# Alternating even and odd heads in the value products of a local attention, two banks taken together

**Trace summary.** One profiled execution on the slowest core, in us unless ns is written; L12 is line 12 of the kernel. 1 busy time (PEld: TensorE's weight loads), 2 busy tenths in 40 slices (PEclk: granted clock), 3 DMA queues, 4 the chain that ended last, 5 costly groups with the idle time before them and its releaser, 6 DMA issues.

```text
span 1701.5 us, 46108 instructions
## 1 busy us (share of the span) xinstructions
PE 1616.2 (95%) x19026; PEld 949.8 (56%) x19026; DVE 1504.9 (88%) x3035; ACT 1051.0 (62%) x1824; POOL 1155.3 (68%) x544
## 2 busy tenths in 40 slices
PE   2789999999999999999999999999999999999998
PEld 1555555565555555555555555555565555555556
DVE  5799999999999999999988999999897887987864
ACT  1556676585666665756657566566585676666653
POOL 1677867766778767777786777876664775756650
PEclk8899999999999999999999999999999999999999
DMA  4200102111001021010111100102101101101020
GB/s 121 50 18 10 25 2 53 26 40 26 17 10 50 5 50 38 2 25 14 41 26 40 26 17 10 50 5 50 38 2 26 25 27 25 29 12 25 2 50 26
DMA packets 74528, 48.33 MB, mean 28 GB/s; under 512 B 5936, under 2 KB 71632, under 8 KB 73552
## 3 DMA queue, kind: packets, MB, share of 16 engines
q1 hardware_dynamic: 74320, 45.38, 10.9%
HBM read 19.93 MB, written 1.05 MB: 12 GB/s over the span
## 4 chain that ended last, share of the span: by engine, by line
PE 75%; DVE 14%; POOL 4%; issue 4%; ACT 1%; DMA 1%; POOLq 0%; SPq 0%; DVEq 0%
PE banks L502 17%; PE banks L402 16%; PE banks L487 9%; PE banks L425 8%; PE banks L554 7%; PE banks L455 6%; PE banks L471 4%; PE banks L566 3%; DVE ss L1163 2%; DVE sm L1199 2%; DVE negm L1189 2%; POOL rot L1487 2%; POOL rot L1497 1%; DVE ms L1156 1%; DVE prob_sum L1209 1%
## 5 line engine op out<-in xcount | busy, mean ns | idle before, releaser
L1497 POOL TENSOR_TENSOR rot<-rot,ny 128x1024 f32<-128x1024 f32 x192 | 365.3, 1904 | 313.8 <-DVE ny L1019 307.0
L1487 POOL TENSOR_TENSOR rot<-rot,ms 128x1024 f32<-128x1024 f32 x192 | 453.9, 2366 | 15.0 <-DVE ms L1156 15.0
L402 PE MATMUL banks<-wqk,xsa 128*128 128x512 f32 x768 | 402.0, 616 | 16.9 <-DMA wqk<-in_wqks 14.8
L502 PE MATMUL banks<-yT,mh 128*128 128x512 f32 x736 | 331.8, 593 | 0.0
L834 ACT ACTIVATE yT<-banks 128x512 f32<-128x512 f32 x384 | 215.1, 594 | 149.5 <-PE banks L487 147.9
L789 ACT ACTIVATE sq<-banks 128x512 f32<-128x512 f32 x384 | 226.3, 597 | 128.2 <-PE banks L402 126.2
L1154 DVE TENSOR_TENSOR rot<-banks,tab 128x512 f32<-128x512 f32 x384 | 259.2, 675 | 27.7 <-ACT sq L789 27.2
L1507 POOL TENSOR_TENSOR pn<-sm,rinv 128x1024 f32<-128x1024 f32 x96 | 184.2, 1918 | 128.5 <-DVE rinv L1216 123.0
L1156 DVE TENSOR_TENSOR ms<-banks,tab 128x512 f32<-128x512 f32 x384 | 261.3, 680 | 0.3 <-POOL rot L1487 0.2
L425 PEld LDWEIGHTS banks<-consts,rot 128*128 128x128 f32 x1536 | 181.7, 143 | 131.0 <-issue 84.4
L1163 DVE TENSOR_REDUCE ss<-sq 128x16 f32<-128x1024 f32 x192 | 231.5, 1209 | 18.0 <-ACT sq L789 18.0
(11 more groups left out here) (132 smaller groups left out, 2007.5 us busy)
## 6 DMA issues: line engine op xcount, KB each, us to landing
x_win<-x_tok SPq DMA_DIRECT2D x144, 128.0 KB, 2.6
wqk<-in_wqks SPq DMA_DIRECT2D x6, 1024.0 KB, 5.1
wv_s<-in_wvt SPq DMA_DIRECT2D x6, 512.0 KB, 4.5
wo_s<-in_wo SPq DMA_DIRECT2D x6, 512.0 KB, 5.8
x_win<-x_tok SPq DMA_DIRECT2D x48, 64.0 KB, 2.1
x_win<-x_tok SPq DMA_DIRECT2D x48, 48.0 KB, 2.1
w_s<-in_w SPq DMA_DIRECT2D x6, 341.0 KB, 3.1
w_s<-in_w SPq DMA_DIRECT2D x6, 192.0 KB, 3.1
```

The lines of the kernel that those rows point to most:

```text
L402: mm(ps[:, (g * 4 + n) % 3, :], xsa[:, c:c + P], wqk[:, n * 512:(n + 1) * 512], start=True, stop=True).then_inc(S["qk_full"], 1)
L502: last = mm(ps[:, 7, :], mh[:, e, p, :], yT[:, e, p, :], start=(n == 0), stop=(n == 2 * PAIRS - 1))
L1487: g.tensor_tensor(rot[:, off % 2, heads, :], rot[:, off % 2, heads, :], ms[:, heads, :], ALU.add).then_inc(S["join_done"], 1)
L1497: g.tensor_tensor(rot[:, off % 2, heads, :], rot[:, off % 2, heads, :], ny[:, off % 2, heads].unsqueeze(2).to_broadcast([P, H, E]), ALU.mu ...
```

**Starting point.**

- time, median of 3 runs: 1704.7 us (1700.53 to 1706.19)
- profiled execution, own time: 1703.27 us
- its span: 1701.5 us
- PE (matmul) busy: 1616.2 us, 95%
- DVE busy: 1504.9 us, 88%
- POOL busy: 1155.3 us, 68%
- ACT busy: 1051.0 us, 62%
- chain that ended last: PE 75%, DVE 14%, POOL 4%, issue 4%
- share of L487 in that chain: 9%
- granted TensorE clock, mean: 0.99

**Task.**

```python
for i in range(6):                      # x: 4 x 512 x 128, 16 heads of 64
    x = attn_layer(shift_tokens(x), Wqkv[i], q_scale[i], k_scale[i], Wo[i]) + x
    x = ffn_layer(shift_tokens(x), ln_g[i], ln_b[i], W1[i], b1[i], W2[i], b2[i]) + x
# attn_layer: q, k l2-normed, scaled and rotated; windows of 32 queries over 64 keys
sim  = einsum('bhwie,bhwje->bhwij', bq, bk2) * 8.0
attn = softmax(where(mask, -max, sim), -1)
out  = einsum('bhwij,bhwje->bhwie', attn, bv2)
return out.reshape(b, n, 1024) @ Wo
```

**Modification.** In `weigh_tokens` the banks of a call are both taken before its first matmul (each `ring_take` holds the waits for its bank), and the loops over window and head half change places: window `i` for the even heads, then for the odd ones, then the next window. Each bank's `full` is incremented by its own last matmul. The calls in `turn` and the order of the ring stay as they are.

```diff
-                for n in range(k0, k1):
-                    bank, full = ring_take(k, ("y", off, n), *([("p", off, 0), ("p", off, 1)] if n == 0 else []))
-                    wp, e = n // 2, n % 2
-                    rows = slice(64 * e, 64 * e + 64)
-                    for i in range(2):
-                        w = 2 * wp + i
+                wp = k0 // 2
+                taken = [ring_take(k, ("y", off, n), *([("p", off, 0), ("p", off, 1)] if n == 0 else [])) for n in range(k0, k1)]
+                for i in range(2):
+                    w = 2 * wp + i
+                    for e, (bank, full) in enumerate(taken):
+                        rows = slice(64 * e, 64 * e + 64)
                         last = mm(bank[:, i * 256:(i + 1) * 256], x_win[rows, t, w, :], pT[rows, :, W * w:W * w + W], start=True, stop=True)
-                    last.then_inc(full, 1)
+                        if i == 1:
+                            last.then_inc(full, 1)
```

**After the run.** The kernel now needs 0.78% more time.

| | before | after |
|---|---|---|
| time, median | 1704.3 us (1700.53 to 1706.19) | 1715.9 us (1715.33 to 1721.71) |
| profiled execution, own time | 1703.27 us | 1721.71 us |
| its span | 1701.5 us | 1719.9 us |
| PE busy | 1616.2 us | 1621.9 us |
| instructions in the trace | 46108 | 46231 |

The changed kernel takes 1.0078 of the time of before (95% interval 1.005 to 1.0106), some 11.6 us more. The profiled execution after was the longest of its four runs, about 6 us above their median, so differences of spans overstate the change by that much.

What follows compares the result with a forecast made beforehand. TensorE was taken to set the pace where the change acts, with at most 205 us on the 192 calls of the products. A gain of about 0 per call left the sum at 1704 us: predicted 1703.5 us, range 1690 to 1712.

Steps and rivals of the forecast that it cites:

- The even and odd heads already run together, so alternation brings nothing.: Calls of the products (L487): passes already run two at a time, so the gain per call is about 0.
- The change adds and removes nothing that TensorE has to do, so the sum stays.: TensorE's chain through the products: no pass, load, copy or byte is removed, so the sum stays at 1704 us.
- Strongest way to slower: a late copy holds up the first product, 21 us.: First product of a call, both banks free: half the calls lose 0.215 us, 21 us, so 1725 us; slower 0.14.

**Why the prediction was wrong.**

The prediction was no change, 1703.5 us; the kernel became 11.6 us slower (1704.3 to 1715.9 us), above the range's end of 1712, on the side that had been given a chance of 0.14.

- *The even and odd heads already run together, so alternation brings nothing.* Right. In a call of the value products two and then four matmul passes are in flight before and after, the weight load that starts 12 ns behind the first pass carries the wait for the second bank even in the old order, and with the new order alone (the second bank taken as late as before) the kernel took 0.9987 of the time of before (0.9974 to 1.0).
- *The change adds and removes nothing that TensorE has to do, so the sum stays.* This is the step that failed. No matmul, load or byte was added, but 123 wait instructions were, since the waits of both banks now stand ahead of a single product. TensorE's list grew from 38,942 to 39,065 entries and is fetched in blocks of 256. The added ones moved the edges of these blocks against the work: breaks of over 0.3 us inside the scores (the products of queries and keys, 128 short passes a tile), at an edge each time, went from 12 with 12.3 us to 24 with 28.7 us. TensorE's idle time in all places that no semaphore and no other engine ended ("issue") went from 17.4 to 23.5 us.
- *Strongest way to slower: a late copy holds up the first product, 21 us.* The side was right, the mechanism wasn't. TensorE's idle time ahead of the products on that copy grew from 0.5 us to 1.5 us, and the first bank was handed over no later (1.14 us after the start of a call, both before and after). The kernel before, with no bank taken earlier but one wait more per call that is already met, has a list of the same length with the block edges in the same places as the changed one; it took 1712.8 us against 1705.3 us (ratio 1.0041, 1.0027 to 1.0054), with 20 of its 22 breaks in the scores behind the same passes. Both banks taken first with the products in the old order gave 1.0042 (1.0026 to 1.0058).
- *The range, 1690 to 1712.* It had no term for the fetching of instructions, though the page before shows it twice: 9.4 us of idle time on "issue" ahead of the scores, and 152 packets on the instruction queue.

The main cause of the slowdown is therefore the 123 added wait instructions, through where they put the block edges. That is shown for about 7.5 of the 11.6 us (1712.8 against 1705.3 us with the met waits alone). The other 4 us are open. The intervals of the whole change (1.005 to 1.0106) and of the run with the met waits (1.0027 to 1.0054) touch, so they may be spread of runs: the kernel before had a median of 1704.3 us in the four executions that the whole change is set against, of 1705.3 us in eight on one chip and of 1707.3 us in 23 on another (1701.7 to 1714.5). That TensorE must wait for the second bank early doesn't account for them by the times. The idle time ahead of the products is 3.7 us after the change, 3.6 with both banks first in the old order, 1.4 before and 1.0 with the met waits; but both banks first in the old order lost 7.7 us (1715.0 against 1707.3), hardly more than the met waits alone.

Nor is the size of the loss foretold by the breaks in the scores. With the met waits alone they took 14.3 us more, and the time grew by 7.5 us. The edges had at the same time moved off other work: TensorE's idle time on "issue" in all places was 17.4 us before and 23.2 us with the met waits, 5.8 more. Three more runs have this difference of idle time and that of the medians within about 3 us of each other: 7.1 us more and 7.7 us slower with both banks first in the old order, 0.3 us more and 2.8 us faster with the new order and the late wait, 2.6 us less and 0.7 us faster in the kernel before shifted by 64 entries. With the whole change they lie further apart: 6.1 us more and 11.6 us slower; and with its list shifted by 148 entries, by waits placed where TensorE idles, 3.7 us more and 9.8 us slower (1715.1 against 1705.3). Where the rest comes from was not found, and a shift that takes the loss back has not been shown.

**What to carry to other kernels.**

Waits are instructions: moving one from the operation that carried it to a place where others already stand makes the list longer, and in a kernel whose list is fetched in blocks this can cost more than the wait. Before ordering matmuls by hand for two row halves, count the passes in flight and look which load carries the wait for the second bank: here this showed that the halves run together already. When idle time on "issue" stands ahead of a burst of short instructions, number the list and look at the distance between the breaks, and sum them over all of the engine's work, since a shift that moves one edge onto a burst can move another off one; and test a suspected early wait against a met one in the same place, which keeps the list and takes the wait away.

**What the runs showed of the hardware.**

- A break in the instruction supply falls on fixed places of the list, 256 entries apart, and mostly repeats from kernel to kernel where the list is the same: both kernels with the old order of products and 39,065 entries broke behind pass 123 of one tile, for 1.18 us each. In the scores, where entries are used up fastest (1.48 us / 256 = 6 ns each), all breaks of over 0.3 us but one lay behind the 76th of a tile's 128 passes; that one came behind the 59th, in the changed kernel with 148 waits at the start. Not every edge late in the scores shows a break: at 98.2 and 546.5 us of the kernel before there was none. In the kernel before, the three longest idle times at an edge, 2.3, 2.2 and 1.9 us, stood not in the scores but ahead of transposes.
- The matmuls of the second head start with those of the first, 12 to 14 ns later by the records (7 ns in the new order), even in the old order, where four entries of passes and their loads for the first head stand ahead of them. The Trainium skill, page "TensorEngine Tiling (Array Packing)", section "Key Properties", says that different tiles can load weights and multiply in parallel; the trace agrees, and shows that the list needn't alternate for it.
- A wait that is met isn't free where TensorE has nothing queued: 148 at the start put the first matmul from 14.73 to 23.99 us. Spread into idle stretches they moved it to 14.97 us.
- After the two longest breaks in the changed kernel the granted clock fell. The windows of TensorE round one of them (stretch, us, PE busy with the passes in flight, clock):

```profile
1338.00:1339.20 1.20, 1.20 (x127) 1.00 0.00 0
1339.40:1341.20 1.80, 0.03 (x2) 1.00 0.00 0
1341.60:1344.60 3.00, 3.00 (x12) 0.50 0.00 0
1345.20:1348.00 2.80, 2.80 (x20) 1.00 0.00 0
```

The clock went from 2.4 to 1.2 GHz behind a break of 2.0 us and was back 3.4 us later; eight transposes that take 1.09 us at the full clock took 1.97 us, and the projection behind them 1.67 us instead of 1.02. A break can thus cost more than its own length, but needn't. The other break of the two, behind pass 127 of a tile with 1.90 us idle, stands in the same place and with the same length in the kernel with both banks first in the old order, and there the clock stayed at 2.4 GHz.
